# Attention on one core: outputs of two key steps in one burst, a table of counts for the maxima, and row maxima issued by SP

**Profile.** How to read it: one execution, slowest core, us unless ns; L and a number is a source line. 1 busy time by engine, 2 the same in 40 slices (tenths; PEclk the granted TensorE clock), 3 DMA queues, 4 the chain that set the end, 5 groups by cost and what they waited for, 6 DMA issues and landing times. The chain is left out here.

```text
span 3609.9 us, 57393 instructions
## 1 busy us (share of the span) xinstructions
PE 3521.1 (98%) x19864; PEld 2206.0 (61%) x19864; DVE 2197.4 (61%) x5314; ACT 1634.9 (45%) x3331; POOL 2071.7 (57%) x1598
## 2 busy tenths in 40 slices
PE   7999999999998999999999999999999999999999
PEld 5888888888775555555555555555555555555487
DVE  6455455455452334777777777777767777777444
ACT  3232232232221113656666665666656666666711
POOL 0333333333333222977887797788779778877900
PEclk9999999999999999999999999999999999999999
DMA  5333333333337996122202211220221222030086
GB/s 177 102 111 102 102 111 102 102 111 102 102 123 194 317 304 176 37 49 66 60 20 69 60 43 46 66 60 22 67 60 34 54 66 60 20 81 25 22 313 236
DMA packets 265835, 358.71 MB, mean 99 GB/s; under 512 B 95452, under 2 KB 105308, under 8 KB 265624
## 3 DMA queue, kind: packets, MB, share of 16 engines
q1 hardware_dynamic: 227976, 325.86, 30.0%
q0 software_dynamic: 17920, 12.82, 1.7%
q10 hardware_dynamic: 19728, 17.34, 1.5%
HBM read 234.18 MB, written 121.38 MB: 98 GB/s over the span
## 5 line engine op out<-in xcount | busy, mean ns | idle before, releaser
L1522 ACT ACTIVATE prb<-banks 128x512 f32<-128x512 f32 (+3 forms) x2560 | 1188.8, 540 | 751.2 <-PE banks L1619 725.9
L1546 DVE TENSOR_REDUCE mx<-banks 128x1 f32<-128x512 f32 x1496 | 986.5, 685 | 352.6 <-PE banks L1604 352.5
L397 POOL DMA_INDIRECT tab_s<-pay,slot x384 | 376.8, 981 | 733.5 <-DVE tokf L695 480.6
L1631 PE MATMUL ops<-prb,vst 128*32 128x512 f32 (+3 forms) x5120 | 602.0, 542 | 2.9 <-POOL prb L1441 1.9
L1549 DVE CUSTOM_DVE_ANT_0 banks<-banks,bias 128x512 f32<-128x512 f32 x980 | 501.2, 523 | 160.7 <-PE banks L1604 160.6
L1460 POOL TENSOR_TENSOR rows<-rows,prb 128x1024 f32<-128x1024 f32 x252 | 596.9, 2397 | 1.6 <-ACT prb L1522 1.6
L1619 PE MATMUL banks<-w_hi,x_hi 97*128 97x512 f32 (+2 forms) x1280 | 502.6, 399 | 15.8 <-ACT prb L1522 13.7
L1619 PE MATMUL banks<-w_lo,x_lo 97*128 97x512 f32 (+2 forms) x1280 | 491.3, 397 | 10.8 <-ACT prb L1522 10.7
L1604 PE MATMUL banks<-x_lo,w_lo 96*128 96x512 f32 (+2 forms) x1280 | 460.8, 370 | 1.5
L1604 PE MATMUL banks<-x_hi,w_hi 96*128 96x512 f32 (+2 forms) x1196 | 434.8, 374 | 1.4
L752 PE MATMUL acc<-x_hi,w_hi 128*128 128x512 f32 x1088 | 430.1, 395 | 5.6 <-DVE qk_lo L597 5.5
(11 more groups left out here) (174 smaller groups left out, 4100.9 us busy)
## 6 DMA issues: line engine op xcount, KB each, us to landing
wgu<-in_e_gu SPq DMA_DIRECT2D x24, 1408.0 KB, 7.0
rows<-in_x SPq DMA_DIRECT2D x16, 1024.0 KB
xn_s<-rows SPq DMA_DIRECT2D x16, 1024.0 KB, 5.1
y_sb<-in_x SPq DMA_DIRECT2D x16, 1024.0 KB
q_hi_s<-qk_hi SPq DMA_DIRECT2D x16, 1024.0 KB
q_lo_s<-qk_lo SPq DMA_DIRECT2D x16, 1024.0 KB
base<-y_sb SPq DMA_DIRECT2D x16, 1024.0 KB
w_hi<-q_hi_s SPq DMA_DIRECT2D x64, 256.0 KB, 5.8
```

The source lines that it names most:

```text
L397: nc.gpsimd.indirect_dma_start(t["tab"], bass.IndirectOffsetOnAxis(ap=slot[:, i, k:k + 1], axis=0), pay[:, i, k, :], None, bounds_check=E ...
L1522: nc.scalar.activation(prb[:, slot(bg, k, h // 2), h % 2, q0:CH], bank("score", bg, GROUP * k + h)[:, q0:CH], ACT.Exp, scale=SCALE).then_i ...
L1546: V.tensor_reduce(mx[:, h * NKT + qt, j:j + 1], held[:, 0:wr], AX.X, ALU.max).then_inc(mred_done, 1)
L1631: last = M(ops[HD * h:HD * (h + 1), q0:CH], vst[p][:, kt, :], prb[:, slot(bg, k, h // 2), h % 2, q0:CH], start=(kt == 0), stop=(r == 3), s ...
```

**Starting point.**

- median of 3 runs: 3617.16 us (3616.88 to 3619.94)
- profiled execution: time, span: 3611.63 us, 3609.9 us
- busy over the span: PE, DVE, ACT, POOL: 98%, 61%, 45%, 57%
- 2400 to 2600 us: PE, DVE, ACT, POOL busy: 196.5, 146.0, 123.6, 154.9 us
- 1400 to 3400 us: PE's scores (L1619) wait for ACT's exponential: 24.4 us, 40 times, longest 1.4 us
- POOL: one add of 128x1024 (L1460): 2397 ns
- granted TensorE clock, 2400 to 2600 us: 1.00 of full speed

**Computes.**

```python
# x: (4, 2048, 512); 16 query heads in 4 groups of 4, head size 32
scores = jnp.einsum('bqkgd,bskd->bkgqs', q, k) * scale
scores = jnp.where(causal, jnp.finfo(scores.dtype).min, scores)
attn = jax.nn.softmax(scores, axis=-1)
out = jnp.einsum('bkgqs,bskd->bqkgd', attn, v)
return out.reshape(B, S, N_EMBD) @ Wo
```

**Patch.** At every second step TensorE runs the outputs of two steps one after the other, in place of one step's outputs at each step; the table of banks follows the same order. The number of maxima products comes from a table of counts by pair of steps, spread over the pair's eight scores, in place of a count worked out from the widths of the products. The transfers of the row maxima are issued on SP's queue, at fixed places among its other transfers, and no longer by ScalarE two steps after the reduction.

```diff
+PIECES_OF_PAIR = (7, 6, 7, 9, 8, 8, 7, 9, 8, 8, 12, 6, 8, 10, 8, 7, 9, 8, 8, 7)
+
+def behind_scores(k):
+    n, u = PIECES_OF_PAIR[k // 2], 2 * GROUP
+    upto = [0] + [min(((x + 1) * n + u // 2) // u, n) for x in range(u)]
+    upto[u] = n
+    half = k % 2 * GROUP
+    return [upto[x + 1] - upto[x] for x in range(half, half + GROUP)]
 def maxima_by_step():
-    steps, pieces = attention_steps(), maxima_pieces()
-    order = [(k + len(steps) - AHEAD) % len(steps) for k in range(len(steps))]
-    room = [0.75 if steps[k][2] >= 2 else 1.0 for k in order]
-    cost = [64 + piece[5] for piece in pieces]
-    first = []
-    for x in range(len(steps)):
-        share = sum(room[:x]) / sum(room) * sum(cost)
-        first.append(sum(1 for n in range(len(pieces)) if sum(cost[:n + 1]) <= share + 1))
-    return first + [len(pieces)]
-def behind_scores(k):
-    first = maxima_by_step()
-    x = (k + AHEAD) % (len(first) - 1)
-    n = first[x + 1] - first[x]
-    return [min(n, 1), min(max(n - 1, 0), 1), min(max(n - 2, 0), 1), max(n - 3, 0)]
+    first = [0]
+    for x in range(2 * len(PIECES_OF_PAIR)):
+        first.append(first[-1] + sum(behind_scores((x - AHEAD) % (2 * len(PIECES_OF_PAIR)))))
+    return first
...
 # SP, the transfers of a group's blocks
                 denominators(n)
+                maxima_row(sp, att, p, n + 2)
                 if n:
                     store((n - 1) // JC // 2, (n - 1) // JC % 2, JC - 1)
                 reciprocals(n)
                 store(i, p, 0)
-                for j in range(1, JC - 1):
-                    denominators(n + j)
-                    reciprocals(n + j)
-                    store(i, p, j)
+                denominators(n + 1)
+                reciprocals(n + 1)
+                maxima_row(sp, att, p, n + 3)
+                store(i, p, 1)
+                denominators(n + 2)
+                if n < JC * END:
+                    maxima_row(sp, att, 1 - p, n + 4)
+                reciprocals(n + 2)
+                store(i, p, 2)
+                if n < JC * END:
+                    maxima_row(sp, att, 1 - p, n + 5)
...
 # ScalarE
-                    for back in (2,):
-                        for g, n in maxima(bg, k - back) if k >= back else maxima(bg - 1, NK + k - back) if bg else []:
-                            if n in ends:
-                                maxima_row(act, att, g % 2, JC * g + ends.index(n))
...
 # TensorE
-                    if k >= LAG:
-                        output(bg, p, k - LAG)
-                    elif prev:
-                        output(bg - 1, 1 - p, NK + k - LAG)
+                    if k % 2:
+                        for x in (k - 1 - LAG, k - LAG):
+                            if x >= 0:
+                                output(bg, p, x)
+                            elif prev:
+                                output(bg - 1, 1 - p, NK + x)
```

More of the change, by code:

```diff
@@ L870 @@
 AHEAD = 20
-def maxima_by_step():
-    steps, pieces = attention_steps(), maxima_pieces()
-    order = [(k + len(steps) - AHEAD) % len(steps) for k in range(len(steps))]
-    room = [0.75 if steps[k][2] >= 2 else 1.0 for k in order]
-    cost = [64 + piece[5] for piece in pieces]
-    first = []
-    for x in range(len(steps)):
-        share = sum(room[:x]) / sum(room) * sum(cost)
-        first.append(sum(1 for n in range(len(pieces)) if sum(cost[:n + 1]) <= share + 1))
-    return first + [len(pieces)]
-def behind_scores(k):
-    first = maxima_by_step()
-    x = (k + AHEAD) % (len(first) - 1)
-    n = first[x + 1] - first[x]
-    return [min(n, 1), min(max(n - 1, 0), 1), min(max(n - 2, 0), 1), max(n - 3, 0)]
+PIECES_OF_PAIR = (7, 6, 7, 9, 8, 8, 7, 9, 8, 8, 12, 6, 8, 10, 8, 7, 9, 8, 8, 7)
[5 more added lines that the diff above has]
+    return [upto[x + 1] - upto[x] for x in range(half, half + GROUP)]
+def maxima_by_step():
+    first = [0]
+    for x in range(2 * len(PIECES_OF_PAIR)):
+        first.append(first[-1] + sum(behind_scores((x - AHEAD) % (2 * len(PIECES_OF_PAIR)))))
+    assert first[-1] == len(maxima_pieces())
+    return first
 def block_ends():
@@ L911, in negate_block, with maxima_row @@
     V.transpose(negt[:, c % 2, :].bitcast(F32), neg[:, c % 2, :].bitcast(F32)).then_inc(att["turned"], 1)
-def maxima_row(act, att, p, c):
+def maxima_row(queue, att, p, c):
     n = c % JC
-    act.wait_ge(att["turned"], c + 1)
-    act.wait_ge(att["c_in"], 16 * NT * c)
+    queue.wait_ge(att["turned"], c + 1)
+    queue.wait_ge(att["c_in"], 16 * NT * c)
     for x in range(NT):
         row = att["qst"][p][R3:R3 + 1, n, :, :].rearrange("o h (q x r) -> o (h q) x r", x=NT, r=HD)
-        act.dma_start(row[:, :, x, :].bitcast(F32),
+        queue.dma_start(row[:, :, x, :].bitcast(F32),
                       att["negt"][HD * x:HD * x + GROUP * NT, c % 2, :].bitcast(F32)).then_inc(att["c_in"], 16)
@@ L1340, in bank_table @@
                             take(reduced, ("piece", g, n), "reduced", g * NM + n + 1 + R)
-                    if bg or k >= LAG:
-                        outputs(bg + (k - LAG) // NK, (k - LAG) % NK)
+                    if k % 2:
+                        for x in (k - 1 - LAG, k - LAG):
+                            if bg or x >= 0:
+                                outputs(bg + x // NK, x % NK)
             for x in (NK - 2, NK - 1):
```

**After the run.** Faster: a run takes 2.6% less time than it did.

The changed kernel takes 3527.45 us (median; 3516.96 to 3532.92), against 3617.02 us before: a ratio of 0.9742 (95% interval 0.9726 to 0.9758), or 93 us by the ratio (90 us between these medians). Forecast were 3557 us.

What follows compares the result with a forecast made beforehand. TensorE was taken to bound the attention stage. Savings of 96 us at bursts and 20 us from the transfers' move, 116 us, less 56 us given back, made 60 us: 3557 us, range 3510 to 3605 us.

Steps and rivals of the forecast that it cites:

- TensorE bounds the stage: Attention stage: TensorE is the limit, busy 196.5 us of 200, while VectorE, ScalarE and GpSimd have slack.
- A joined burst saves its way in and out: TensorE's output bursts: joining two saves 0.10 us on entry, 0.12 on exit, 0.11 at the first score; 96 us in all.
- Eight scores go through three banks: Score banks: score eight waits for the fifth exponential, 0.15 us in some 13 full-width pairs a group, giving back 31 us.
- GpSimd's adds and VectorE's banks: Attention stage: GpSimd's adds, 2.4 us each, and VectorE's four banks for eight maxima give back another 25 us.
- The net of the joined bursts: Attention stage: 96 us saved by joining bursts, less 31 us for score banks and 25 us for GpSimd and VectorE.
- Moving the transfers: Row maxima's transfers leave ScalarE's queue for SP's, removing 20 us of the 24.4 us that TensorE waits at scores.
- The way to the slower side: Banks stall scores and maxima 0.45 us in every pair, 144 us against 116 us; kernel 3645 us; chance of slower 0.11.

**Why the kernel is 93 us faster, and the forecast of 60 us was too small.**

The main cause is that TensorE, which bounds the attention stage, loses less time between its products: the stage fell from 2016 to 1921 us. The largest part is the joined bursts. Outputs of two steps in one burst halved the number of changes between score and maxima products and outputs, and what these changes cost fell from 215 to 102 us, while the excess between scores and maxima rose from 65 to 82 us. Three parts make up the gain, in this order: moving the row maxima's transfers from ScalarE's queue to SP's (0.9898 of before alone), the even table of maxima counts (0.9854 with both), and the joined bursts (0.9742 with all three; on top of the other two 40 us by the ratio, 48 us of the stage). The split hangs on the order: with the old count of maxima the joined bursts gained 21 us (0.9840 against 0.9898), and the table then 35 us.

- *TensorE bounds the stage, and what it spends beyond streaming is paid in full.* Right: with the transfers' move alone TensorE is busy 1847 of the 1850 us from 1450 to 3300 us, and it waits at no score. With single bursts, the move and the table, exponentials of half the columns did not change the time (0.9856 against 0.9854).
- *A joined burst saves its way in and out, about 0.3 us, 96 us for 320 pairs.* Right, and a little small: over the 638 bursts of the stage before, the way in, the way out and the slow first product came to 215 us, 0.34 us each, so 319 fewer are worth 107 us. The Trainium skill, TensorEngine Tiling (Array Packing), Key Properties, says that changing the tiling mode, not just the tile, drains TensorE. That fits the traces here: outputs of 32-column tiles are followed by the sums after 0.88 us, the pace inside a burst, and the cost appears only between them and the 128-column products.
- *Eight scores go through three banks, so the eighth starts after 3.3 us where TensorE would be there after 3.15 us: 31 us come back.* Right in kind: where the banks set the pace it started 3.29 to 3.31 us after the first. But this held in half of the full-width pairs only; in the others TensorE needed longer by itself, or waited for VectorE. Exponentials of half the columns gained 23 us with pairs (26 us of the stage) and nothing with single bursts (6 us of the stage), so some 20 us is the size.
- *GpSimd's adds and VectorE's banks give back another 25 us.* Only VectorE's part can be seen, and no run cut it by itself. With pairs and half exponentials 53 us of excess are left between scores and maxima, against 24 us with single bursts. In three of the 12 full-width pairs of a group, loads of maxima products wait for VectorE, and the eight scores take 0.2 to 0.3 us more than with single bursts less one burst's 1.21 us (0.10, 1.00 and 0.11 us): some 12 us in 16 groups, an estimate. The rest is not assigned. No wait of ScalarE for GpSimd shows in the changed kernel, where it had been 18 us before.
- *The net of the joined bursts.* The sum had 96 less 56, which is 40 us. By the accounts of the starts, pairs on top of the other two parts saved 107 us and gave back 58 us, 48 us by the stage and 40 us by the ratio. That the ratio gives the very 40 us is in part luck: the sum did not ask which count of maxima the pairs go with, and with the old one they gained 21 us.
- *Moving the transfers gains 20 of the 24.4 us for which TensorE waits at scores.* This term was mis-sized: with that move alone the kernel fell by 36 us. The sum took the waits as they are printed. By the distance from start to start the same 40 stops cost 35 us, since a product's printed duration (0.39 us) overlaps its neighbour's (0.23 us from start to start) and the first product behind a stop takes another 0.10 us. With the move all 40 are gone.
- *The table of counts* had no term in the sum. With single bursts it is worth 5 us of the stage (16 us by the ratios), and with pairs 33 us (35 us by the ratios, 0.9840 against 0.9742). Its effect with pairs lies between scores and maxima, where the excess falls from 112 to 82 us; that bunched maxima wait for their four banks fits this, and is not shown by itself.
- *The way to the slower side was a stall of 0.45 us in every pair.* The banks did not stall by themselves that long: 23 us over 192 full-width pairs is about 0.1 us each. But the pairs alone, with ScalarE still issuing, were slower than before (1.0082): ScalarE's four issues, 2.4 us in all, fell between the two steps of a pair, the last score waited up to 1.8 us, the granted clock fell to 0.65 in the 4 us behind such a stop, and the excess between scores and maxima rose from 65 to 182 us, which ate the 93 us saved at the bursts. The sum treated the two parts as adding up; in fact the move to SP is what makes the pairs pay.

By the ratios two terms explain the difference: 37 in place of 20 us for the move, 16 in place of none for the table, 40 for the pairs as forecast, which is 93 us. By the stages it is 42, 5 and 48 us. The forecast named the paths that the runs showed, sized the move too small and left out the table.

**What to carry to other kernels.**

A longer run of one kind of work on the bounding engine saves seams, but it uses up the slack of every buffer ring that feeds it: count what the last item of the run waits for, and look for engines that stop for something else in the middle of it. Parts of a change can have the opposite sign by themselves, so price them in the order in which they make room for each other. Price a stop by the distance between the starts of the products around it, and not by the wait as printed: here 24.4 us of waits were 35 us of time.

**What the runs showed of the hardware.**

- Four issues of 2 KB transfers held ScalarE for 2.4 us (0.5 to 0.6 us each, with one exponential slipped in behind the first), while a transfer landed in a median of 1.7 us from its issue: an issue was about a third of its transfer's time, and four in a row were longer than that. The Trainium skill, DMA: Bandwidth & Descriptors, Issuing engines are not separate DMA queues, says that another issuing engine saves only the sequencer's time, usually small beside the DMA. The first half fits here: SP's issues take as long (four in 2.41 us), and what was gained by the move, 36 us of the kernel, is ScalarE's time. Small beside the DMA it was not, at 0.6 us of 1.7 us.
- A stop of about a microsecond could cost twice. With the pairs alone, TensorE idled 0.92 us at a score, and the granted clock of the following 4 us was 0.65. The outputs of 256 columns there took 0.86 us to the next kind of work in place of 0.45 us, about the ratio of 2.4 to 1.2 GHz. Not every stop did so: before the change, a wait of 1.36 us at 2401 us was followed by a granted clock of 1.00 from 2402 to 2406 us. Over the whole run the mean granted clock was 0.988 with the pairs alone and 0.993 before, which is some 18 us of TensorE's time, an estimate.
